# Three pairs of cache block copies moved behind the last scatters and the list's read

## The edit

In GpSimd's program the fetches of units 2 and 3 move from between the second and the third group's scatters to behind the fourth group's; the fetches of units 4 and 5 move from there to behind the gathers of the listed angles, where 6 and 7 are. In SyncE's program the stores of units 2 and 3 move from ahead of the list's read to behind W3's load, and W3's load now waits until all four tiles of the list have landed.

```diff
@@ -754,17 +754,17 @@
         sp.wait_ge(sem("raw_out"), 2)
         sp.wait_ge(sem("raw_high"), 1)
         load(m["raw"][:], "wqt", "raw_in")
-        for u in range(FETCH, 2 * FETCH):
-            store(u)
         sp.wait_ge(sem("rows_padded"), 16 * GP)
         for i in range(2):
             sp.wait_ge(sem(f"scattered{i}"), 16 * GP * ROUNDS // 2)
         for p in range(GP):
             sp.dma_start(m["xn"][:, p, :], dram["listed"][128 * p:128 * p + 128]).then_inc(sem(f"x_in{p}"), 16)
+        for p in range(GP):
+            sp.wait_ge(sem(f"x_in{p}"), 16)
         sp.wait_ge(sem("raw_out"), 3)
         sp.wait_ge(sem("raw_high"), 2)
         load(m["raw"][:], "w3t", "w3_in")
-        for u in range(2 * FETCH, UNITS):
+        for u in range(FETCH, UNITS):
             store(u)
         sp.wait_ge(sem(f"blocks_out{FETCH - 1}"), 16 * UNITS // FETCH)
         load(m["wo"][:], "wot", "wo_in")
@@ -814,19 +814,17 @@
                                     bounds_check=N - 1, oob_is_err=False).then_inc(sem("rows_padded"), 16)
         scatter(0)
         scatter(1)
+        scatter(2)
+        scatter(3)
         for u in range(FETCH, 2 * FETCH):
             fetch(u)
-        scatter(2)
-        scatter(3)
-        for u in range(2 * FETCH, 3 * FETCH):
-            fetch(u)
         for p in range(GP):
             pool.wait_ge(sem(f"x_in{p}"), 16)
             pool.tensor_copy(m["listed_idx"][p][:], m["xn"][:, p, D + AT_ROPE:D + AT_DEST + 1]).then_inc(sem("idx_ready"), 1)
         for p in range(GP):
             pool.wait_ge(sem("idx_ready"), p + 1)
             gather_angles(pool, t, m["rope_listed"][p], m["listed_idx"][p][:, 0:1], sem(f"rope_listed_in{p}"))
-        for u in range(3 * FETCH, UNITS):
+        for u in range(2 * FETCH, UNITS):
             fetch(u)
         for at in range(FETCH):
             pool.wait_ge(sem(f"blocks_out{at}"), 16 * UNITS // FETCH)
```

More of the change, by code:

```diff
@@ L816, in gpsimd_program @@
         scatter(1)
-        for u in range(FETCH, 2 * FETCH):
-            fetch(u)
         scatter(2)
         scatter(3)
-        for u in range(2 * FETCH, 3 * FETCH):
+        for u in range(FETCH, 2 * FETCH):
             fetch(u)
```

## The program it belongs to

```python
    x = x + _L0_cond_ref(x, itok_B_1_198, L0_cond_weights)
    x = x + _L1_cond_ref(x, L1_cond_W_base, L1_cond_Wt, L1_cond_A, L1_cond_B_w, L1_cond_Wp, L1_cond_scaling, itok_B_0_3)
    x = x + _L2_cond_ref(x, L2_cond_Wq, L2_cond_Wk, L2_cond_Wv, L2_cond_Wo, L2_cond_q_norm_scale, L2_cond_k_norm_scale, L2_cond_k_blocks, L2_cond_v_blocks, itok_Bx257_0_4111, itok_B_37_3939)
    x = x + _L3_cond_ref(x, L3_cond_W, L3_cond_A, L3_cond_Bm, L3_cond_scalings, itok_B_0_6)
```

```python
        k_blocks = k_blocks.at[blk, :, off, :].set(k.transpose(0, 2, 1, 3))
        v_blocks = v_blocks.at[blk, :, off, :].set(v.transpose(0, 2, 1, 3))
        k_all = k_blocks[block_tables].transpose(0, 2, 1, 3, 4).reshape(Bx, G, -1, HD)
        ...
        allowed = (kpos[None, None, :] <= pos[:, :, None]) & (kpos[None, None, :] > pos[:, :, None] - WINDOW)
        scores = jnp.where(allowed[:, None, None, :, :], scores, -jnp.inf)
```

## The kernel as it stood

| | |
|---|---|
| time, median of 3 runs | 246.08 us (245.11 to 247.55) |
| the profiled execution's own time | 247.4 us |
| its span, slowest core (core 3) | 245.6 us |
| spans of the 8 cores | 232.4 to 245.6 us |
| TensorE matmul, busy | 198.9 us (81%) |
| VectorE, busy | 145.5 us (59%) |
| ScalarE, busy | 91.7 us (37%) |
| GpSimd, busy | 82.2 us (33%) |
| queue of GpSimd's DMAs | 19.04 MB, 29.5% of 16 DMA engines |
| queue of SyncE's DMAs | 17.96 MB, 23.2% of 16 DMA engines |
| chain that ended last | TensorE 49%, VectorE 16%, DMA 16%, issue 10%, ScalarE 4% |

### Its profile

How to read it: one execution, slowest core, us unless ns; L and a number is a source line. 1 busy time by engine, 2 the same in 40 slices (tenths; PEclk the granted TensorE clock), 3 DMA queues, 4 the chain that set the end, 5 groups by cost and what they waited for, 6 DMA issues and landing times.

```text
span 245.6 us, 3630 instructions; the slowest of 8 cores (232.4 to 245.6 us)
## 1 busy us (share of the span) xinstructions
PE 198.9 (81%) x1249; PEld 147.8 (60%) x1249; DVE 145.5 (59%) x453; ACT 91.7 (37%) x213; POOL 82.2 (33%) x85
## 2 busy tenths in 40 slices
PE   0669969599899526898999909796896999999884
PEld 0454736255577315677888706674784688678672
DVE  4983695817415911568559574879689269455020
ACT  3110604124337310324133554665555366542310
POOL 2604267256747502800414274514414040000000
PEclk9999997889999955999999995999999799999999
DMA  7998969996895299968542045723214130010101
GB/s 174 290 306 280 328 189 284 250 307 146 236 246 190 71 238 324 203 167 270 177 169 85 13 137 121 205 75 112 77 40 112 44 91 27 0 45 0 43 4 51
DMA packets 11164, 37.62 MB, mean 153 GB/s; under 512 B 3181, under 2 KB 4033, under 8 KB 8260
## 3 DMA queue, kind: packets, MB, share of 16 engines
q0 software_dynamic: 6128, 19.04, 29.5%
q1 hardware_dynamic: 4770, 17.96, 23.2%
q10 hardware_dynamic: 242, 0.32, 0.4%
HBM read 28.11 MB, written 13.93 MB: 171 GB/s over the span
## 4 chain that ended last, share of the span: by engine, by line
PE 49%; DVE 16%; DMA 16%; issue 10%; ACT 4%; another core or an unknown queue 2%; POOL 1%; SPq 0%; POOLq 0%; DVEq 0%
PE bank L297 10%; PE bank L1382 5%; PE bank L901 5%; DMA xn<-listed 5%; PE bank L1369 5%; DMA listed<-stage,list_idx 4%; DMA fetch<-in_kv_rows,cache_idx 4%; PE bank L1334 3%; PE bank L1321 3%; PE bank L1403 3%; PE bank L855 3%; DMA attn_kvt<-blocks,row_idx 2%; PE bank L892 2%; PE bank L1407 2%; PE bank L872 2%
## 5 line engine op out<-in xcount | busy, mean ns | idle before, releaser
L1309 POOL DMA_INDIRECT attn_kvt<-blocks,row_idx x24 | 25.2, 1048 | 38.4 <-PE bank L1369 26.1
L1491 ACT ACTIVATE attn_prob<-attn_prob,attn_low 128x336 f32<-128x336 f32 x32 | 18.2, 569 | 22.4 <-DVE attn_low L1589 18.5
L794 POOL DMA_INDIRECT listed<-stage,list_idx x16 | 18.6, 1162 | 15.7 <-DVE stage L592 12.2
L1589 DVE CUSTOM_DVE_ANT_0 attn_prob<-bank,attn_mask 128x336 f32<-128x336 f32 x32 | 14.9, 504 | 14.5 <-PE bank L1334 14.0
L892 PE MATMUL bank<-xg,blocks 32*128 32x512 f32 x128 | 16.3, 649 | 3.5 <-DVE stage L590 3.5
L1382 PE MATMUL bank<-attn_ot,wo 128*128 128x128 f32 x128 | 15.7, 277 | 1.5 <-issue 1.0
L1321 PE MATMUL bank<-ident,attn_prob 128*112 128x128 f32 x96 | 16.8, 285 | 0.0
L1345 PE MATMUL bank<-ident,attn_kvt 112*128 112x112 f32 x48 | 8.5, 295 | 9.7 <-DMA attn_kvt<-blocks,row_idx 7.3
L1382 PEld LDWEIGHTS bank<-attn_ot,wo 128*128 128x128 f32 x128 | 14.8, 192 | 2.3 <-issue 2.3
L1369 PE MATMUL bank<-attn_pt,attn_kvt 112*64 112x128 f32 x192 | 14.6, 289 | 0.4 <-ACT attn_pt L1480 0.3
L892 PEld LDWEIGHTS bank<-xg,blocks 32*128 32x128 f32 x128 | 7.1, 205 | 11.3 <-issue 11.0
(11 more groups left out here) (274 smaller groups left out, 498.5 us busy)
## 6 DMA issues: line engine op xcount, KB each, us to landing
blocks<-fetch SPq DMA_DIRECT2D x8, 672.0 KB
xn<-listed SPq DMA_DIRECT2D x4, 258.0 KB, 12.2
wt<-in_wt SPq DMA_DIRECT2D x1, 1024.0 KB
x_own<-in_x_rows SPq DMA_DIRECT2D x1, 1024.0 KB, 12.9
wpt<-in_wpt SPq DMA_DIRECT2D x1, 1024.0 KB, 16.0
raw<-in_wbt SPq DMA_DIRECT2D x1, 1024.0 KB
raw<-in_wkvt SPq DMA_DIRECT2D x1, 1024.0 KB
raw<-in_wqt SPq DMA_DIRECT2D x1, 1024.0 KB
```

Of the source, the lines that this page charges most:

```text
L794: pool.indirect_dma_start(dram["listed"], bass.IndirectOffsetOnAxis(ap=m["list_idx"][:, n:n + 1], axis=0), m["stage"][:, n % STAGED, :], None,
L1309: pool.indirect_dma_start(kvt[row % QUAD][0:CP, c].rearrange("p k g d -> p (k g d)"), None, by_position, bass.IndirectOffsetOnAxis(ap=s["r ...
L1491: sc.activation(p, p, ACT.Exp, bias=low[:, b % 2, g:g + 1], scale=-1.0, accum_out=rsum[:, b % 2, g:g + 1]).then_inc(exped, 1)
L1589: v.tensor_tensor_reduce(prob[b % 2][:, g, :], s_ps[g % 2][:, 0:NPOS], mask[b % 2][:], 1.0, 3e38, ALU.add, ALU.min, low[:, b % 2, g:g + 1] ...
```

## Measured

The kernel now needs 2.9% more time.

| | before | after |
|---|---|---|
| time, median of 4 runs each | 246.01 us | 253.40 us |
| ratio after to before, 95% interval | | 1.0286, 1.0193 to 1.0379 |
| the profiled execution's own time | 247.4 us | 254.02 us |
| its span, slowest core | 245.6 us (core 3) | 252.2 us (core 1) |
| spans of the 8 cores | 232.4 to 245.6 us | 243.7 to 252.2 us |

The change made the kernel 2.9% slower. Disturbed executions are left out of every ratio here, so a ratio need not be the quotient of the medians beside it.

What follows compares the result with a forecast made beforehand. TensorE's wait for the list's read was taken to bound the stretch, its gain then lost at ScalarE's gate behind the block copies' stores. 246.1 plus 4 gave about 250 us; predicted 249.5 us, range 244 to 255.

Steps and rivals of the forecast that it cites:

- What bounds the stretch, and the gain: Between 63 and 120 us TensorE waits for the list's read; it lands some 3 us sooner, gaining 3 to 5 us.
- The gate at ScalarE: ScalarE's write of kv_listed waits for the first fetch buffer's stores; squares start at about 128.5 us, 4 us later.
- two rounds of 15 us through the buffers: After stores landing near 99 us, two more fetch-and-store rounds of about 15 us end near 129 us, against 118.4.
- the sign that both buffers were free: Wo's load at 118.39 us shows both last stores landed; squares start at 124.43 us, so about 6 us to spare.
- The term that was too small: Behind the squares, scatters, attention's gathers and all else move by the same 4 us; TensorE's lower clock mentioned without a size.
- The second gate: At GpSimd's listed scatters: no gate of their own was forecast; they move by the same 4 us as the squares.
- The way to the other side: Rounds take 12 us, gate opens by 122 us, 2 to 4 us gain remains: 243 us; chance of over 1% faster 0.20.

## Review

### Why the prediction was right in its way and short in its size

The forecast was slower, 249.5 us in a range of 244 to 255, against 246.01 us before; 253.40 us was measured.

The main cause is that the chain of cache block copies ends some 12 us later, and two consumers wait for its end: ScalarE, which may write kv_listed only when the first fetch buffer is free, and GpSimd, which may scatter new keys and values into the blocks only when all stores have landed. In the kernel before, the last load behind the stores was issued at 118.39 us and the first squares of the listed keys started at 124.43 us, waiting for TensorE. After the change it was issued at 130.94 us and the squares started at 128.37 us, having waited 11.80 us for a store. Delaying only the last pair's fetches in the kernel before, from 102 to 116 us, gave 251.43 us and a ratio of 1.0224.

Step by step:

- *What bounds the stretch, and the gain.* The forecast said that TensorE waits for the list's read and that this wait shrinks. It did: on core 1 the four tiles had landed at 90.3 us instead of 94.6 us, and TensorE's idle time for the list fell from 9.8 us to 4.4 us on the slowest cores. The read was issued 3.9 us earlier on the slowest cores (2.6 us on core 1 in both kernels), not up to 1.5: on the slowest cores the last group's four scatters began at 71.35 instead of 74.66 us, now without the fetches and stores of one pair beside them.
- *The gate at ScalarE.* The forecast put the first squares of the listed keys, ScalarE's first work behind the gate, at 128.5 us; they started at 128.37 us. It reached this by two rounds of 15 us through the buffers (a fetch and a store each), starting near 99 us. They really took 13.75 us (102.68 to 116.43) and 11.94 us (116.43 to 128.37), from a start at 102.68 us: the first store was issued 0.4 us behind W3's load and landed 11.01 us later, against 5.70 and 4.54 us for the later ones. That W3's load slowed it is likely but not shown. Two errors cancelled, so the right time of the squares is partly luck. The forecast also took the load of Wo at 118.39 us as the sign that both buffers were free. That load waits for the second buffer alone; after the change the first one was free 2.6 us ahead of it (128.37 against 130.94 us), so the slack in the kernel before was, by estimate from this, nearer 8.6 us than 6.
- *The term that was too small: nothing was added behind the gate.* The forecast moved everything behind the squares by the same 4 us and only noted that TensorE might come back at a lower clock. That had a price. TensorE had idled for 9.21 us, came back at a granted clock of 0.50, and its twelve matmuls for one tile of keys took from 130.60 to 135.88 us, 5.28 us, where the full clock does a tile in 2.72 us. From the first to the fourth squares it took 11.38 us instead of 8.11 us. This 3.27 us is the difference between the 4 us of the forecast and the 7.2 us by which attention starts later. The lower clock accounts for 2.56 us of it; the fourth squares came another 0.9 us late at the full clock, for which no cause is shown. By the Trainium skill, "TensorE: Matmul & The Clock Gate", section "What's actually happening", the array's clock passes half its pulses after idling and all of them after activity; the 0.50 and 1.00 of this trace agree.
- *The second gate was not priced.* The forecast had GpSimd's scatters follow the squares. They are held by a gate of their own. With the values of the listed keys put into a buffer that no block copy uses, so that ScalarE waits for no store, the squares started at 118.18 us, and the kernel still took 251.84 us (ratio 1.0235), since GpSimd's eight scatters ran from 132.84 us and TensorE waited 16.61 us for the gathers of attention. It didn't change the sum, because behind ScalarE's gate the last scatter of listed keys came later still (144.02 us in the whole change against 141.86 us here).
- *The way to the other side.* The forecast's condition for a faster kernel was rounds of 12 us each, with the gate open by 122 us. The rounds came near it, 13.75 and 11.94 us, but on top of a start 3.7 us later than assumed; and 99 plus two rounds of 12 us is 123 us, not 122.

The change has two parts. With only W3's load put behind the read, the ratio to the kernel before was 0.9962 (0.9879 to 1.0045), so alone this part costs nothing that can be told. With only the pairs moved and W3's load straight behind the read's issue, it was 1.013 (0.9937 to 1.0324), and with both 1.0286. The times don't settle how the parts add up, since the intervals overlap; the traces show a part for each. On core 7 with only the pairs moved, ScalarE waited 9.31 us until a store had landed and the squares started at 123.24 us. With both parts they started at 125.80 us on the same core, 2.56 us later, since the stores started at 90.57 instead of 86.12 us.

The Trainium skill, "DMA: Bandwidth & Descriptors", section "Anatomy of one DMA — SWDGE (gpsimd) path", gives a DMA that GpSimd issues a fixed part of about 2 us, most of it the confirmation that the last byte has landed. No run here splits a fetch in that way; what the trace shows is the whole of each link, 7.20 and 7.36 us for a fetch and 4.54 to 5.70 us for a store.

### What to carry to other kernels

A background copy through a few buffers is a chain of its own, with a length and a deadline: fetch plus store, times the rounds, counted back from the first consumer that its end holds. Compare its end with that consumer's start before moving any link of it behind something else; here the slack was 6 to 9 us and one round costs 12 to 14 us. Look for every consumer of the same end, buffers that are used again included, since taking away one gate only shows the next; and where the wait falls on TensorE, price its restart at the lower clock too.

### What the runs showed that was not expected

The cores that had been early lost more than the slowest one. Before, core 0 and core 4 started the squares of the listed keys at 115.45 and 114.45 us, behind TensorE; after, at 122.25 and 122.98 us, behind a store. That is 6.8 and 8.5 us later, against 3.9 us between the slowest cores. Their spans grew from 235.0 and 234.0 us to 246.7 and 245.8 us, by 11.7 and 11.8 us, while the slowest core's grew by 6.6 us. Their slack had been smaller: Wo's load was issued 3.0 and 1.5 us ahead of the squares there, and 6.0 us ahead on core 3. So the time of the slowest core shows the smaller part of what such a change costs.
